# Softmax exponentials over two PSUM banks at a time in the last group of attention heads

### What does this kernel compute?

```python
B, SQ, SKV, D, H = 4, 1024, 2048, 512, 16      # W = D // H = 32
def attention(x_q, x_k, x_v, mask, Wq, bq, Wk, bk, Wv, bv):
    q, k, v = _heads(x_q @ Wq.T + bq), _heads(x_k @ Wk.T + bk), _heads(x_v @ Wv.T + bv)
    scores = einsum('bhqw,bhkw->bhqk', q, k) / sqrt(W) - 10000.0 * (1.0 - mask)
    h = einsum('bhqk,bhkw->bhqw', softmax(scores), v)
    return h.transpose(0, 2, 1, 3).reshape(B, SQ, D)

def ffn(x, m1, m2, mb, w1, w2, b2):             # 32 blocks of 64; one of each block is kept
    keep = argmax(einsum('bl,lxy->bxy', x @ m1, m2) + mb, axis=-1)
    mid = relu(x @ w1 at keep)
    return mid @ w2 at keep + b2

x = x + tanh(g_xattn) * attention(_layernorm(x), ctx, ctx, mask, ...)
x = x + tanh(g_ffn) * ffn(_layernorm(x), ...)
```

### Which lines change?

In the last group (score number `LAST_SCORE` and up) ScalarE skips the odd scores. At each even one it waits for that score and the next, and takes one exponential over the two neighbouring banks, 128 x 1024, to the tiles of two neighbouring heads; it then counts two exponentials at once. TensorE's instructions and their order are not touched; its score still waits for the count that frees the bank four scores back. The first three groups are as before.

```diff
-                act.wait_ge(scores_ready, SCORES * u + q + 1)
-                act.activation(probs[u % 2, jj][:, h, :], banks[:, score_bank(SCORES * u + q), :], ACT.Exp
-                               ).then_inc(exp_done, 1)
+                n = SCORES * u + q
+                if n < LAST_SCORE:
+                    act.wait_ge(scores_ready, n + 1)
+                    act.activation(probs[u % 2, jj][:, h, :], banks[:, score_bank(n), :], ACT.Exp).then_inc(exp_done, 1)
+                elif q % 2 == 0:
+
+                    act.wait_ge(scores_ready, n + 2)
+                    act.activation(probs[u % 2, jj][:, h:h + 2, :], banks[:, score_bank(n):score_bank(n) + 2, :], ACT.Exp
+                                   ).then_inc(exp_done, 2)
```

### What did one profiled run look like?

The page is one execution under the profiler, slowest core; times in us unless marked ns, Lnnn a source line. Parts: engine busy times, 40 slices in busy tenths (PEclk is TensorE's granted clock), DMA queues, the critical chain, the costliest instruction groups (busy, mean ns, idle before and its releaser), DMA issues.

```text
span 422.5 us, 5969 instructions; the slowest of 8 cores (418.3 to 422.5 us)
## 1 busy us (share of the span) xinstructions
PE 399.1 (94%) x2127; PEld 144.4 (34%) x2127; DVE 335.9 (80%) x652; ACT 211.8 (50%) x370; POOL 246.6 (58%) x125
## 2 busy tenths in 40 slices
PE   0979999999999999999999999999999998899996
PEld 0434334343342222222222222222255443445443
DVE  1845899999889988888898888677668999697841
ACT  3364244734438766676777667799951211101100
POOL 1062387998766989998989899797870000101000
PEclk9989999999999999999999999999999999999999
DMA  7999999989985800510006000143000232223230
GB/s 201 255 262 177 257 186 320 318 269 316 344 265 171 256 7 1 156 44 0 2 1 201 0 2 0 52 123 128 0 27 0 41 60 50 57 50 70 50 76 26
DMA packets 41262, 50.91 MB, mean 121 GB/s; under 512 B 20096, under 2 KB 29968, under 8 KB 40976
## 3 DMA queue, kind: packets, MB, share of 16 engines
q1 hardware_dynamic: 36624, 33.75, 31.6%
q0 software_dynamic: 4608, 16.78, 12.5%
HBM read 29.11 MB, written 9.44 MB: 91 GB/s over the span
## 4 chain that ended last, share of the span: by engine, by line
PE 76%; DVE 14%; DMA 4%; issue 3%; ACT 2%; SPq 0%; ACTq 0%; DVEq 0%
PE banks L1054 15%; PE banks L1041 13%; PE banks L145 10%; PE banks L147 10%; PE banks L146 10%; PE banks L1017 8%; PE banks L1060 4%; PE banks L679 3%; PE banks L630 2%; DVE maxima L940 2%; DMA arena<-in_WkT 2%; DMA arena<-in_WqT 2%; DVE arena L1390 2%; DVE arena L1384 1%; DVE peak L1382 1%
## 5 line engine op out<-in xcount | busy, mean ns | idle before, releaser
L907 ACT ACTIVATE arena<-banks 128x512 f32<-128x512 f32 x256 | 134.8, 600 | 43.9 <-PE banks L1041 41.5
L940 DVE TENSOR_REDUCE maxima<-banks 128x1 f32<-128x512 f32 x144 | 93.3, 686 | 17.5 <-PE banks L1017 16.7
L1041 PE MATMUL banks<-Q_stack,K_stack 98*128 98x512 f16 x256 | 84.1, 382 | 0.2
L521 DVE CUSTOM_DVE_ANT_0 banks<-banks,arena 128x512 f32<-128x512 f32 x112 | 73.9, 721 | 5.9 <-PE banks L679 5.8
L1054 PE MATMUL banks<-arena,V 128*32 128x512 f32 x512 | 69.0, 604 | 0.6 <-ACT arena L893 0.6
L858 POOL TENSOR_TENSOR arena<-arena 128x1536 f32<-128x1536 f32 (+1 forms) x16 | 50.9, 3179 | 17.9 <-ACT arena L907 17.9
L1223 POOL TENSOR_TENSOR V<-V,arena 128x512 f32<-128x512 f32 x4 | 5.1, 1268 | 92.3 <-PE banks L147 92.3
L1017 PE MATMUL banks<-K_stack,Q_stack 97*128 97x512 f16 x144 | 55.2, 383 | 2.3 <-DVE maxima L940 1.1
L958 DVE TENSOR_TENSOR banks<-banks,arena 128x512 f32<-128x512 f32 (+1 forms) x59 | 48.2, 817 | 10.0 <-ACT arena L907 9.6
L1041 PEld LDWEIGHTS banks<-Q_stack,K_stack 98*128 98x128 f16 x256 | 22.7, 97 | 87.1 <-ACT arena L907 70.0
L863 POOL TENSOR_TENSOR arena<-arena 128x1536 f32<-128x1536 f32 (+1 forms) x16 | 50.9, 3180 | 2.3
(11 more groups left out here) (141 smaller groups left out, 516.5 us busy)
## 6 DMA issues: line engine op xcount, KB each, us to landing
arena<-in_w POOLq DMA_DIRECT2D x16, 512.0 KB, 10.3
w_spilled<-arena POOLq DMA_DIRECT2D x16, 512.0 KB, 8.8
K_stack<-w_spilled SPq DMA_DIRECT2D x6, 1024.0 KB, 7.4
arena<-in_ctxT SPq DMA_DIRECT2D x8, 512.0 KB, 9.9
K_stack<-arena SPq DMA_DIRECT2D x32, 128.0 KB, 7.3
K_stack<-V SPq DMA_DIRECT2D x16, 128.0 KB, 6.5
arena<-w_spilled SPq DMA_DIRECT2D x2, 1024.0 KB, 11.0
arena<-in_WkT SPq DMA_DIRECT2D x2, 512.0 KB, 7.2
```

What stands on the lines that cost most here:

```text
L521: dve.tensor_tensor_reduce(out=bank, in0=bank, in1=mask_b[:, c * N:(c + 1) * N], scale=1.0, scalar=LOWEST, op0=ALU.add, op1=ALU.max, accum ...
L907: act.activation(probs[u % 2, jj][:, h, :], banks[:, score_bank(SCORES * u + q), :], ACT.Exp).then_inc(exp_done, 1)
L940: dve.tensor_reduce(maxima[:, g, column:column + 1], bank, AX_X, ALU.max).then_inc(slot_free, 1)
L1041: pe.matmul(banks[:, score_bank(n), :], K[0:ROWS, h, j // ST, g, j % ST * P:(j % ST + 1) * P], Q[0:ROWS, g, h, :], start=True, stop=True). ...
```

### What were the times without the change?

| | before |
|---|---|
| time, median of 3 | 423.33 us (422.51 to 423.37) |
| profiled execution: its time | 424.29 us |
| its span, slowest core | 422.5 us |
| TensorE matmul busy | 399.1 us, 94% |
| VectorE busy | 335.9 us, 80% |
| GpSimd busy | 246.6 us, 58% |
| ScalarE busy | 211.8 us, 50% |
| exponentials (L907) | 256, 600 ns each, 134.8 us |
| score matmuls (L1041) | 256, 84.1 us |
| value matmuls (L1054) | 512, 69.0 us |

### What happened to the run time?

New time over old: 1.027, so slower.

| | before | after |
|---|---|---|
| time, median | 422.92 us (421.92 to 423.37) | 434.14 us (432.64 to 435.46) |
| ratio | | 1.027 (95% interval 1.0238 to 1.0301) |
| profiled execution: span, slowest core | 422.5 us | 431.1 us |
| ScalarE busy | 211.8 us | 211.2 us |
| TensorE matmul busy | 399.1 us, 94% | 400.2 us, 93% |

The kernel became 11.2 us slower. In some executions the cores of one die ran at a lower granted clock and took some per cent longer; all times in this document are of the other executions. The two spans in the table differ by 8.6 us only, because one core of the profiled execution before, core 6, reached attention's last group late, at 270.81 us against 266.55 to 268.33 on the seven others; the median core's span went from 419.2 to 430.0 us.

What follows compares the result with a forecast made beforehand. The prediction took TensorE to bound attention's last group; 12 waits x 0.87 = 10.4 us plus 0.5 us at the end gave +10.9 us, 434.2 us. It predicted 434 us, 429.5 to 437 in 8 of 10 cases.

Steps and rivals of the forecast that it cites:

- The limit in this group: Attention's last group: TensorE sets the pace at 1.97 us a half unit; what the change takes from ScalarE is off the path.
- How long a pair is away: Last group, scores 2 and 3: their banks are free only 0.51 + 1.05 = 1.56 us after score 3 starts, about 1.6 with semaphore.
- How soon TensorE is back: Last group: the next half's score 2 writes the same pair three scores after score 3, 3 x 0.24 = 0.73 us.
- How many stalls: Last group: 12 waits in 16 halves; the first has none and three follow denominators.
- what one of them costs: Last group: TensorE waits about 0.87 us for the pair each time, 10.4 us over 12 waits.
- The end of the group: TensorE's 0.85 us wait for GpSimd's sum goes; ScalarE's last exponential ends about 0.6 us later; 0.5 us added.
- strongest case for a faster kernel: Last group: the long exponential returns its banks within 0.73 us, nothing stalls, the end saves 0.85 us: 422.5 us; faster 0.04.
- The rivals: Last group: two-bank exponentials cost more or disturb TensorE; or sums fed two terms at a time hold ScalarE up; no chances given.
- The total: Whole kernel: waits of 10.4 us and 0.5 us at the group's end sum to +10.9 us, 434.2 us.

### Why was the prediction right, and where its terms were off?

The main cause of the 11.2 us: TensorE, which sets the pace of attention's last group, stalls twelve times for a pair of PSUM banks whose joint exponential is not over. In each half unit TensorE issues scores 0, 1 and 2, eight value matmuls and score 3. So the pair of scores 2 and 3 is filled only behind the values, its exponential starts only then, and TensorE wants the pair back three scores later. Before, a half unit took 1.97 us with no wait for a bank; with the change it takes 2.88 us in each half unit with a stall. From the last denominators ahead of the group to the first matmul of the feed-forward part the kernel before takes 41.79 us and the kernel after 52.55, +10.76. Moving the value matmuls out from between a pair's two scores, with the wide exponentials and the pairs kept, took this stretch to 43.59 us and the kernel to within 0.37% of the one before (ratio 1.0037, interval 1.0017 to 1.0056).

- **The limit in this group, right.** The prediction said that TensorE sets the pace and that ScalarE's saving is off the path. ScalarE's busy time fell by 0.6 us in all, and the kernel became 11.2 us slower.
- **How long a pair is away, right.** Foreseen were about 1.6 us from the start of score 3 until TensorE may write the pair again: 0.51 until the exponential starts, 1.05 for it, and the semaphore. The trace after has 0.49 + 1.03 + 0.05 = 1.57 us. That the first term fits is in part luck: the 0.51 had been read at a unit's first exponential, behind the denominators, and in the place of the stalls a narrow exponential starts after 0.42 us and a wide one after 0.49. The Trainium skill, page "ScalarE: Activation LUTs", section "What ACT_TABLE_LOAD costs", gives 186 ns + 0.833 ns an element for an ACTIVATE with immediate scale and bias; by that rule an estimate of 612 ns at 512 elements and 1039 at 1024. This trace agrees within 2%: 599 and 1022 ns.
- **How soon TensorE is back, slightly off.** The prediction took 3 x 0.24 = 0.73 us for the three scores between, from a mean of four. That mean hides an uneven spacing: four scores between two sets of values take 0.97 us, of which the one just ahead of the values takes 0.31 (in the trace after the values start 0.32 us behind it, 287.74 to 288.06), which leaves 0.66 for the three others, 0.22 each. So the stall is 1.57 - 0.66 = 0.91 us and not 0.87. The Trainium skill, page "TensorE: Matmul & The Clock Gate", section "Back-to-back issue gap", gives N/2.4 + 2.5 ns for the isolated gap, about 216 ns at N = 512, and about 131 ns a matmul for a sustained stream of weight load and matmul pairs. The scores here are such pairs, and they stand 0.22 us apart at a granted clock of 1.00: that is the first figure and not the second, and the measurement decides.
- **How many stalls, right; what one of them costs, off.** Foreseen were twelve of 0.87 us each, in all of the sixteen halves but the first and the three that follow denominators, whose 0.98 us cover the stall. The waits after count exactly 12. One of them costs only about 0.5 us in place of 0.91, since TensorE already waited in that half for ScalarE's copy of the group before (3.07 us from values to values in place of 2.59). 11 x 0.91 + 0.5 = 10.5 us, against the 10.4 foreseen: the stall that was sized too small and the one that costs only half cancel.
- **The end of the group, the right direction, almost three times too large, with one row misread.** Foreseen: TensorE's wait of 0.85 us for GpSimd's sum goes, ScalarE's queue takes over, and +0.5 us remain. ScalarE's queue did take over: the last exponential, the copy of 1.79, the table load of 1.28 and two more copies form the end of the chain now. Against the last score they start 0.48 us later than before, where 0.6 was foreseen. But before, the last of these copies had itself waited for TensorE's last denominators (0.20 us) and started 0.78 us behind the one ahead of it; now it starts 0.48 us behind it. From the last score to the feed-forward part are 5.78 us after and 5.60 before, +0.18. The 0.85 us are an idle time of the weight loads. The same timeline has one of 0.84 us ahead of the weight loads of nearly every burst of scores, where the chain shows no gap either. The matmuls before had no gap there: six values start at 307.73 us and take 1.43, to 309.16, and the denominators start at 309.10 (lines below). So there were no 0.85 us to save: all that TensorE does behind the last score took 4.63 us before and takes 4.48 after, 0.15 less. The prediction's strongest case for a faster kernel, 422.5 us, rested on those 0.85 us.
- **The rivals.** A wide exponential is neither slow nor a disturbance: two narrow ones started and released jointly, with TensorE's order as it was, cost the group +10.77 us, the wide one +10.76. The joint start alone, each narrow exponential freeing its own bank, costs +5.41, and the joint release on top of it the other 5.36; a joint release alone was not run. And the sums on GpSimd and VectorE, fed two heads at a time, do not hold the group up, since with the values moved away and the same feeding 8.96 us of the 10.76 are gone.
- **The total.** Foreseen were +10.9 us; the parts measured add up to 10.5 + 0.18 = 10.7, and the group lost 10.76. The mechanism holds, but that 434.2 and the median of 434.14 us are so close is luck: the terms were off both ways, and the four runs lie between 432.64 and 435.46 us.

The end of the group in the kernel before (timeline, slowest core):

```profile
307.73 1.43 PE L1054 MATMUL banks<-arena,V 128*32 128x512 f32 x6
...
309.10 1.07 PE L1060 MATMUL banks<-arena 128*32 128x512 f32 x8
```

The end of the chain of waits in the kernel after shows the handover to ScalarE (start us, us, what):

```profile
315.41 0.34 PE banks L1047
...
315.83 1.02 ACT arena L913
316.86 1.79 ACT K_stack L929
...
318.67 1.28 ACT L930
...
319.96 0.20 ACT warm L930
320.17 0.48 ACT arena L893
320.65 0.50 ACT arena L934
...
321.19 0.40 PE banks L1457 x2
```

One point is argued and not shown. With the values between the pairs, pairing still costs 1.02 us against narrow exponentials in that order. Its chain shows four waits of about 0.3 us behind a queue on ScalarE, and the loss lies where they lie (0.21, 0.59 for two of them, 0.22); but no run took that queue away.

### What carries over to other kernels?

Merging two instructions of an engine that is not the bottleneck saved nothing here, and such a merge couples two buffers: they start at the later input and come free at the later end. Before such a merge, set the time for which the pair is away (start lag, the wide instruction, the semaphore) against the time until the in-order producer comes back, and count what lies between the pair's two writes, for it is lost from the budget. Here the same merge cost 10.8 us with eight value matmuls inside the pair and 1.8 with them between the pairs, of which 0.8 are the price of that order alone; with four banks and this little slack, single hand-offs were best in both orders. And when a wait is read from a profile as time to be saved, look whether the matmuls themselves stood still, and not only the weight loads.

### What did the runs show of the hardware?

- A wide exponential (128x1024 over two banks) took 1022 ns against 599 for 128x512, and in a row 0.92 against 0.51 us. It started 0.49 us after its last score's matmul started, a narrow one in the same place 0.42 us. That difference of 0.07 us, seen at each stall looked at, was not expected. The chains show where it lies: from the end of the score's matmul to the wide exponential there are 0.09 us, with ScalarE's queued wait as a step of its own (286.57 to 286.66), and to the narrow one 0.02 us without such a step (306.46 to 306.48 with the joint start alone). Why the wide one has that step is not explained by a run.
- A change of TensorE's order can cost though no score waits for a bank: with narrow exponentials, scores 2 and 3 behind the values in place of score 3 alone made the group 0.78 us longer. The values that wait for ScalarE's copy of the group before then waited 1.1 us in place of 0.6, and the rest lies at the group's end, where the chain now runs through GpSimd's last two sums.
- A score matmul (98 rows, 128 columns, fp16) was followed by another after 0.22 us, and by a value matmul (128 rows, 32 columns, fp32) after 0.31 to 0.32. Which of these differences makes the 0.1 us was not tested.
